# A two-layer selective scan with an expert block and a recurrence: a rewritten prologue, and two norms whose small arithmetic moves from the vector engine to the Pool engine

## The chip, the cores and the metric

The kernel runs on one core of a Trainium2 chip. Its time is device time in microseconds (us), from runs that are repeated; one further execution was recorded by the hardware profiler, and every duration below comes from that one. The engines are PE (matmul), DVE (vector), ACT (activations), POOL (general purpose), and SP, which here only issues DMAs. All data are float32.

## The reference, cut to what matters

The input is `x` of 4096 tokens by 256 features. Four parts follow one another; the first and third are sequential in the tokens.

```
xn = layernorm(x)
for i in 0, 1:                                   # two selective-scan layers
    n  = rmsnorm(xn) * norm_w[i]
    xc, z = split(n @ Win[i].T)                  # 512 channels each
    xc = silu(causal_conv(xc, conv_w[i], 4 taps) + conv_b[i])
    dt, B, C = split(xc @ Wx[i].T, [64, 16, 16])
    delta = softplus(dt @ Wdt[i].T + bdt[i])
    h[t] = exp(delta*A)*h[t-1] + delta*xc*B      # 512 channels x 16 states
    y = sum over states(h*C) + Dp*xc
    xn = xn + (y * silu(z)) @ Wout[i].T
s = xn;  x = x + s * silu(ffn(layernorm(x)))     # one expert, 256-512-256
xn = layernorm(x)                                # the second norm
x = x + rnn(xn) * silu(experts(xn))              # tanh recurrence, 8 experts
```

## The kernel before, in words

The tokens are cut into 8 chunks of 512. One layer on one chunk is a unit; the 16 units are ordered so that layer 1 of a chunk follows layer 0 of the next one. A unit is one slot of 64 steps. A step holds one scan instruction on DVE (line 1414) over 128 rows (32 channels by 4 states) and 512 tokens; two steps make a pair, for which DVE first forms the scan's input (`bx`, line 1402). ACT makes the decay factors ahead of each scan (`PA`, line 1310, three buffers), PE spreads `u = delta*xc` over the states (`UX`, line 904), POOL multiplies the results by `C` (`ring`, line 1740, which reads and writes 128x1024 elements) and saves the last column (`carry`, line 1737), and PE sums over the states (`PY`, line 916). `ring` has 18 places, so DVE cannot run far ahead of POOL and PE.

Beside this each slot prepares the next unit's input and does one chunk's share of the norms, the expert blocks and the output sums. `slot_jobs` lists the PE jobs of a slot in order; a planner gives them steps, and the other engines are written with labels that count these steps ("after step 13"). Every engine runs its instructions strictly in its written order and waits on semaphores.

The layernorm of the input (ln1) is done for chunk 0 in the prologue and for chunks 1 to 7 in the slots 0, 2, ..., 12. DVE takes mean and variance (lines 1435 and 1438). Then come, on arrays of 128x4: variance plus eps on DVE (1440), a power of -1/2 on POOL (1757), three DVE instructions (1443, 1445, 1447) that make the second variance, which the first layer's rms norm needs, again a power on POOL, and three DVE instructions (1450, 1451, 1454) for scale and bias. ACT applies them with eight instructions (1148). The second layernorm (ln2), in the slots 3, 5, ..., 15, has one DVE instruction ahead of its power (1502) and one behind it (1506), then four on ACT. Its eighth chunk is done after the slots.

The prologue makes the first unit's scan input with nothing beside it: PE transposes the normed chunk (twice, as two scalings of it are wanted), then four tiles of the projection `x` (line 811), four tiles of the convolution, as four matmuls each with diagonal weights (`cdiag`), one ACT instruction for silu over all four tiles between two loads of activation tables, the projection `dbc` to dt, B and C, and two tiles of `delta`. ACT copies each result out of the two PSUM banks `PD`. softplus is relu plus log(1+exp(-|v|)); POOL adds its halves and multiplies by `xc`. SP stores B and C to DRAM and reads them back spread over the partitions (`brep`, `crep`), and spreads delta (`dx`).

Of the kernel before, what the change touches and what calls it, by code (L numbers as in the profile page):

```python
# [100 lines left out]
def slot_jobs(s):  # L101
# [39 lines left out]
    if post is None:  # L141
# [8 lines left out]
PROLOGUE = ([("trn", 0, d) for d in range(DT)] + [("trr", 0, d) for d in range(DT)] + [("x", 0, m) for m in range(ET)]  # L150
            + [("cv", 0, m) for m in range(ET)] + [("dbc", 0)] + [("dl", 0, m) for m in range(2)])
# [128 lines left out]
VEC = [("norm_w", NL * DT), ("conv_b", NL * ET), ("f1b", MF), ("bi", DT), ("bh", DT), ("h1b", NCH * MH)]  # L280
# [4 lines left out]
def build(nc, a, out, x1_d, x2_d, g_d, g2_d, xi_d, bc_d):  # L285
    with ExitStack() as top:
# [41 lines left out]
        sm = sb(top, "sm", [P, 15, NT])  # L328
        xi_st = p3[:].rearrange("p t d -> p (t d)").rearrange("p (m n) -> p m n", m=DT)
# [70 lines left out]
        q_mul, q_ok, x2_mul, ln2_two, bias_half = sem("q_mul"), sem("q_ok"), sem("x2_mul"), sem("ln2_two"), sem("bias_half")  # L400
        late_tanh, back_hi, back_lo, back_last = sem("late_tanh"), sem("back_hi"), sem("back_lo"), sem("back_last")
# [69 lines left out]
        def _(sp):  # L471
# [226 lines left out]
            for dst, name in ((ident, "ident"), (vecT, "vecT")):  # L698
                sp.dma_start(dst[:], a[name]).then_inc(w_in[0], 16)
            load_winx(0)  # L700
            load_cdiag(0)
            load_wx(0)
            sp.dma_start(acol[:], a["acol"]).then_inc(acol_in, 16)
            load_wdt(0)
# [7 lines left out]
            for h in range(2):  # L712
                load_b(0, h)
            for h in range(2):
                load_c(0, h)
            widen_delta(0)
            widen_delta(1)
            for s in range(NU):
                upto = pace(beside(s))
                for ct in range(NCT):  # L720
                    upto(4 * ct + 3)
                    if NCT * s + ct + 2 < NCT * NU:
                        widen_delta(NCT * s + ct + 2)
                if s + 1 < NU:
                    for h in range(2):
                        load_b(s + 1, h)
                    for h in range(2):
                        load_c(s + 1, h)
# [55 lines left out]
        def _(pe):  # L784
# [44 lines left out]
            def job(s, name):  # L829
# [29 lines left out]
                if kind == "dbc":  # L859
                    wait(pe, "xc_ok", n + 1)  # L860
# [74 lines left out]
            for name in PROLOGUE:  # L935
                straight(job(-1, name))
            pe.wait_ge(w_in[1], 16 * 4)
            widen_u(0)
            widen_u(1)
            for s in range(NU):  # L940
# [144 lines left out]
        def _(act):  # L1085
# [11 lines left out]
            def hist(unit):  # L1097
                if unit:
# [215 lines left out]
            straight(ln1_apply(0, 0))  # L1314
            act.wait_ge(w_in[0], 16 * 2)
            for name in PROLOGUE:
                evict(name)
                if name == ("trr", 0, DT - 1):
                    act.wait_ge(acol_in, 16)
                    act.activation(acol[:].rearrange("p l q -> p (l q)"), acol[:].rearrange("p l q -> p (l q)"), ACT.Exp).then_inc(S["acol_ok"], 1)  # L1320
                if name == ("cv", 0, ET - 1):
                    silu_x(0)
# [69 lines left out]
        def _(dve):  # L1392
# [37 lines left out]
            def ln1_stats(c, at):  # L1430
                yield at
                dve.wait_ge(x_in, 16 * (c + 1))
                wait(dve, "ln1_ok", 2 * NT * c)
                for t in range(NT):
# [4 lines left out]
                wait(dve, "ln1_mv", NT * (c + 1))  # L1439
                dve.tensor_scalar(sm[:, 0, :], mv1[:, :, 1], EPS, None, ALU.add).then_inc(S["ln1_eps"], 1)  # L1440
                yield at + 4
                wait(dve, "ln1_pow", c + 1)
                dve.tensor_tensor(sm[:, 2, :], sm[:, 1, :], sm[:, 1, :], ALU.mult).then_inc(S["ln1_t1"], 1)
                wait(dve, "ln1_t1", c + 1)
                dve.tensor_tensor(sm[:, 13, :], sm[:, 2, :], mv1[:, :, 1], ALU.mult).then_inc(S["ln1_t2"], 1)
                wait(dve, "ln1_t2", c + 1)
                dve.tensor_scalar(sm[:, 14, :], sm[:, 13, :], EPS, None, ALU.add).then_inc(S["ln1_t3"], 1)
                yield at + 8
                wait(dve, "ln1_pow2", c + 1)
                dve.tensor_tensor(sm[:, 5, :], sm[:, 1, :], sm[:, 4, :], ALU.mult).then_inc(S["ln1_sc"], 1)  # L1450
                dve.scalar_tensor_tensor(out=sm[:, 6, :], in0=mv1[:, :, 0], scalar=-1.0, in1=sm[:, 1, :], op0=ALU.mult,
                                         op1=ALU.mult).then_inc(S["ln1_nb"], 1)
                wait(dve, "ln1_sc", c + 1)
                dve.scalar_tensor_tensor(out=sm[:, 7, :], in0=mv1[:, :, 0], scalar=-1.0, in1=sm[:, 5, :], op0=ALU.mult,
                                         op1=ALU.mult).then_inc(S["ln1_nb"], 1)
# [14 lines left out]
            def first_sum(s, unit):  # L1470
                c = chunk(unit)
                for h in range(2):
                    yield end(s, ("out", unit, h))
                    wait(dve, "ln1_ok", 2 * NT * c + NT)
# [15 lines left out]
            def third_sum(c, at):  # L1490
# [4 lines left out]
                wait(dve, "x2_ok", c + 1)  # L1495
                for t in range(NT):
# [4 lines left out]
                wait(dve, "ln2_mv", NT * (c + 1))  # L1501
# [356 lines left out]
```

## Time and profile before

| | us |
|---|---|
| median of 3 runs | 2219.49 (2219.03 to 2221.04) |
| the profiled execution | 2217.13 |
| its span, first to last instruction | 2215.3 |
| DVE busy | 2003.5 (90%) |
| PE, POOL, ACT busy | 1832.1, 1503.1, 1408.3 |
| first scan starts | 63.48 |

Rows of a timeline give the start of an instruction or of a merged run of like ones, its length, the engine and line, what is written from what, how many, and in brackets how long the engine had been idle and what ended that. The rows themselves stand below.

### The profile page before, as it was taken

The numbers are of one execution on the slowest core, as the hardware profiler recorded it, in microseconds if no ns is written. First come the engines' busy times: TensorE is split into PE (matmuls) and PEld (weight loads), VectorE is DVE, ScalarE is ACT, GpSimd is POOL, SyncE is SP. The second block draws the span as 40 slices with busy tenths as digits, with TensorE's granted clock in tenths as the row PEclk, the third lists the DMA queues.
The fourth block names the chain that finished last, engine by engine and source line by source line (L and its number), as shares of the span: only waits on it lengthen the run. The fifth ranks groups of instructions, "written<-read, shape, count | busy, mean of one in ns | idle before, by whom it ended". The sixth has DMA issues, their size and how long they took to land. (4 is left out here: it accounts for less than half of the span.)

```text
span 2215.3 us, 24879 instructions
## 1 busy us (share of the span) xinstructions
PE 1832.1 (83%) x6578; PEld 876.5 (40%) x6578; DVE 2003.5 (90%) x1995; ACT 1408.3 (64%) x2167; POOL 1503.1 (68%) x1190
## 2 busy tenths in 40 slices
PE   5697768889797888889797888978897898866896
PEld 2344323434343344434344344433433344332475
DVE  0899999999999989998999989999999999999756
ACT  3666658657675766757686676767677576756431
POOL 0668787867777667776777677776777677676600
PEclk9899979999999999989999999999999999987899
DMA  3324233433335242343434233352324323143352
GB/s 116 82 60 115 59 99 76 147 83 107 100 81 161 56 141 63 105 144 91 118 87 146 71 119 88 80 172 72 113 67 137 110 63 96 30 131 93 114 182 96
DMA packets 110792, 225.47 MB, mean 102 GB/s; under 512 B 10478, under 2 KB 30702, under 8 KB 108860
## 3 DMA queue, kind: packets, MB, share of 16 engines
q1 hardware_dynamic: 110652, 223.87, 35.3%
q8 instruction: 56, 0.92, 0.2%
q14 instruction: 84, 0.69, 0.1%
HBM read 131.03 MB, written 25.69 MB: 71 GB/s over the span
## 5 line engine op out<-in xcount | busy, mean ns | idle before, releaser
L1414 DVE TENSOR_TENSOR_SCAN ring<-PA,carry,bx 128x512 f32<-128x512 f32 x1024 | 1258.6, 1271 | 90.0 <-ACT PA L1310 78.5
L1740 POOL TENSOR_TENSOR ring<-ring,crep 128x1024 f32<-128x1024 f32 x512 | 1208.3, 2360 | 40.9
L1310 ACT ACTIVATE PA<-dx,acol 128x512 f32<-128x512 f32 x1024 | 690.4, 687 | 493.0 <-DVE ring L1414 446.7
L1402 DVE TENSOR_TENSOR bx<-UX,brep 128x1024 f32<-128x1024 f32 x512 | 617.2, 1208 | 56.0 <-PE UX L904 55.9
L1737 POOL COPY carry<-ring 128x2 f32<-128x2 f32 x512 | 108.0, 211 | 416.0 <-DVE ring L1414 404.5
L904 PE MATMUL UX<-u,sel 128*128 128x512 f32 x512 | 283.3, 638 | 59.8 <-POOL u L1728 39.5
L916 PE MATMUL PY<-ring,gather 128*32 128x512 f32 x2048 | 270.5, 650 | 61.7 <-POOL ring L1740 61.7
L811 PE MATMUL PD<-xc,cdiag 128*128 128x512 f32 x512 | 245.5, 615 | 32.9 <-ACT xc L1212 29.0
L822 PE MATMUL PD<-w,hid 128*128 128x256 f32 x704 | 185.0, 402 | 0.0
L904 PEld LDWEIGHTS UX<-u,sel 128*128 128x128 f32 x512 | 95.1, 200 | 200.9 <-issue 158.3
L811 PE MATMUL PD<-xT,w 128*128 128x512 f32 x352 | 164.6, 603 | 9.8 <-ACT hid L1234 4.9
L811 PEld LDWEIGHTS PD<-xc,cdiag 128*128 128x128 f32 x512 | 98.6, 196 | 167.4 <-issue 167.4
L811 PE MATMUL PD<-xrT,winz 128*128 128x512 f32 x256 | 129.3, 630 | 38.7 <-ACT zs L1201 17.9
L822 PEld LDWEIGHTS PD<-w,hid 128*128 128x128 f32 x704 | 142.6, 203 | 40.1 <-issue 19.8
L811 PE MATMUL PD<-xrT,winx 128*128 128x512 f32 x256 | 132.2, 642 | 22.9 <-ACT xc L1205 12.1
L822 PE MATMUL PD<-woutT,zs 128*128 128x256 f32 x480 | 117.0, 397 | 34.9 <-DVE zs L1420 25.0
L1087 ACT ACT_TABLE_LOAD x112 | 143.7, 1283 | 2.8 <-PEq L1848 0.7
L1747 POOL TENSOR_TENSOR delta<-delta,soft 128x512 f32<-128x512 f32 x64 | 81.4, 1271 | 94.3 <-ACT soft L1144 94.3
L916 PEld LDWEIGHTS PY<-ring,gather 128*32 128x32 f32 x2048 | 55.9, 114 | 223.4 <-issue 137.1
L822 PEld LDWEIGHTS PD<-woutT,zs 128*128 128x128 f32 x480 | 94.3, 199 | 64.8 <-DVE zs L1420 29.5
L811 PEld LDWEIGHTS PD<-xT,w 128*128 128x128 f32 x352 | 66.4, 192 | 97.3 <-issue 76.9
L811 PEld LDWEIGHTS PD<-xrT,winz 128*128 128x128 f32 x256 | 48.5, 200 | 107.9 <-issue 107.4
(147 smaller groups left out, 1715.8 us busy)
## 6 DMA issues: line engine op xcount, KB each, us to landing
dx<-delta SPq DMA_DIRECT2D x256, 256.0 KB, 3.7
brep<-bc_d SPq DMA_DIRECT2D x64, 256.0 KB, 3.2
crep<-bc_d SPq DMA_DIRECT2D x64, 256.0 KB, 3.1
cdiag<-in_cdiag SPq DMA_DIRECT2D x14, 1024.0 KB, 6.6
p<-in_L_attn_x SPq DMA_DIRECT2D x16, 512.0 KB, 6.7
w<-in_h1w SPq DMA_DIRECT2D x16, 512.0 KB, 5.0
w<-in_h2w SPq DMA_DIRECT2D x16, 512.0 KB, 6.3
winx<-in_winT SPq DMA_DIRECT2D x14, 512.0 KB, 4.8
```

Source lines behind the costliest of these rows:

```text
L811: mm = pe.matmul(bank[0:n], w, x, start=(i == 0), stop=(i == len(parts) - 1))
L822: mm = pe.matmul(bank[:, j * DM:(j + 1) * DM], w, x, start=(i == 0), stop=(i == len(parts(t)) - 1))
L904: pe.matmul(UX[:, k % 2, :], sel[:, q, :], u[:, et % 2, :], start=True, stop=True).then_inc(S["ux_ok"], 1)
L916: mm = pe.matmul(PY[CH * q:CH * q + CH, :], gather[:], ring[:, g % RING, :], start=False, stop=True, tile_position=(0, CH * q), skip_group ...
L1087: act.preload_act_table_set(name)
L1310: act.activation(PA[:, g % 3, :], dx[:, k % 3, :], ACT.Exp, scale=acol[:, layer(s), i:i + 1]).then_inc(S["a_ok"], 1)
L1402: dve.tensor_tensor(bx[:, pair % 3], UX[:, k % 2, :].unsqueeze(1).broadcast_to([P, 2, TC]), brep[:, h:h + 2, :], ALU.mult).then_inc(S["bx_ ...
L1414: dve.tensor_tensor_scan(ring[:, g % RING, :], PA[:, g % 3, :], bx[:, g // 2 % 3, g % 2, :], carry[:, layer(s), i:i + 1], ALU.mult, ALU.ad ...
L1737: pool.tensor_copy(carry[:, layer(s), 2 * p:2 * p + 2], ring[:, g:g + 2, TC - 1:TC].rearrange("p a b -> p (a b)")).then_inc(S["keep"], 1)
L1740: pool.tensor_tensor(ring[:, g:g + 2, :], ring[:, g:g + 2, :], crep[:, h:h + 2, :], ALU.mult).then_inc(S["mul"], 1)
L1747: pool.tensor_tensor(own, own, soft[:, e % 2, :], ALU.add).then_inc(S["delta_ok"], 1)
```

## The change

Three things are changed. First, all arithmetic of both norms behind mean and variance, except for the eighth ln2, is issued by POOL: eps, the squares, the powers, and the biases, the latter as a product with a negated mean that POOL makes itself (`mneg`).

Second, the prologue. ACT scales the copy for the rms norm first and the plain one second; PE transposes token tile by token tile as they come. Three of the four convolution tiles are computed on DVE, one `tensor_scalar` and three `scalar_tensor_tensor` each with weights from `vecT`; only the fourth is on PE. silu is applied per tile. The transposes of the plain copy (`trn`) move behind the two delta tiles. The first add of softplus and the first `u` are made by DVE and not by POOL.

Third, SP's order: `cdiag` is loaded after the small weights, and each slot's first spreading of delta is issued between the two halves of `brep`.

```diff
-PROLOGUE = ([("trn", 0, d) for d in range(DT)] + [("trr", 0, d) for d in range(DT)] + [("x", 0, m) for m in range(ET)]
-            + [("cv", 0, m) for m in range(ET)] + [("dbc", 0)] + [("dl", 0, m) for m in range(2)])
+PROLOGUE = ([("trr", 0, d) for d in range(DT)] + [("x", 0, m) for m in range(ET)] + [("cv", 0, ET - 1), ("dbc", 0)]
+            + [("dl", 0, m) for m in range(2)] + [("trn", 0, d) for d in range(DT)])
...
             for h in range(2):
                 load_b(0, h)
+                widen_delta(h)
             for h in range(2):
                 load_c(0, h)
-            widen_delta(0)
-            widen_delta(1)
+            widen_delta(2)
...
+            banks = [open_job(("trr", 0, d)) for d in range(DT)]
+            for t in range(NT):
+                wait(pe, "ln1_ok", t + 1)
+                for d in range(DT):
+                    mm = pe.transpose(banks[d][:, t * P:(t + 1) * P], p2[:, t, d * P:(d + 1) * P], ident[:])
+                    if t == NT - 1:
+                        close(mm, ("trr", 0, d))
+            for m in range(ET):
+                straight(job(-1, ("x", 0, m)))
+            straight(job(-1, ("cv", 0, ET - 1)))
+            pe.wait_ge(wx_in, 16)
+            bank = open_job(("dbc", 0))
+            for k in range(ET):
+                if k < ET - 1:
+                    pe.wait_ge(xc_first, k + 1)
+                else:
+                    job_taken(pe, ("cv", 0, ET - 1))
+                mm = pe.matmul(bank[0:RDBC], wxT[:, k, :], xc[:, xslot(0, k), :], start=(k == 0), stop=(k == ET - 1))
...
+            wait(act, "ln1_nb", 1)
+            scale_rows(p2, p3, sm[:, 5, :], sm[:, 7, :], "ln1_ok")
+            wait(act, "ln1_nb", 2)
+            scale_rows(xn[:, 0], p3, sm[:, 1, :], sm[:, 6, :], "ln1_ok")
...
+            evict(("x", 0, 0))
+            load_set(SILU)
+            evict(("x", 0, 1))
+            first_silu(0)
+            evict(("x", 0, 2))
+            evict(("x", 0, 3))
+            for m in (1, 2):
+                first_silu(m)
...
-                dve.tensor_scalar(sm[:, 12, :], mv2[:, :, 1], EPS, None, ALU.add).then_inc(S["ln2_eps"], 1)
-                yield at + 6
-                wait(dve, "ln2_pow", c + 1)
-                wait(dve, "ln2_ok", NT * c)
-                dve.scalar_tensor_tensor(out=sm[:, 11, :], in0=mv2[:, :, 0], scalar=-1.0, in1=sm[:, 3, :], op0=ALU.mult,
-                                         op1=ALU.mult).then_inc(S["ln2_nb"], 1)
...
+            for m in range(ET - 1):
+                job_taken(dve, ("x", 0, m))
+                own = xc[:, xslot(0, m), :]
+                dve.tensor_scalar(own, xc0[:, m, 0:TC], vec("conv_w", KC * m), vec("conv_b", m), ALU.mult, ALU.add).then_inc(conv_ok, 1)
+                for k in range(1, KC):
+                    dve.wait_ge(conv_ok, KC * m + k)
+                    dve.scalar_tensor_tensor(out=own, in0=xc0[:, m, k:k + TC], scalar=vec("conv_w", KC * m + k), in1=own, op0=ALU.mult,
+                                             op1=ALU.add).then_inc(conv_ok, 1)
...
+            def ln1_scales(c):
+                wait(pool, "ln1_pow", c + 1)
+                pool.tensor_tensor(sm[:, 2, :], sm[:, 1, :], sm[:, 1, :], ALU.mult).then_inc(S["ln1_t1"], 1)
...
+            def ln2_root(c):
+                wait(pool, "ln2_mv", NT * (c + 1))
+                wait(pool, "ln2_ok", NT * c)
+                pool.tensor_scalar(sm[:, 12, :], mv2[:, :, 1], EPS, None, ALU.add).then_inc(S["ln2_eps"], 1)
+                pool.tensor_scalar(mneg2[:], mv2[:, :, 0], -1.0, None, ALU.mult).then_inc(ln2_neg, 1)
+                root(3, 12, "ln2_eps", "ln2_pow", c + 1)
+                wait(pool, "ln2_pow", c + 1)
+                pool.wait_ge(ln2_neg, c + 1)
+                pool.tensor_tensor(sm[:, 11, :], mneg2[:], sm[:, 3, :], ALU.mult).then_inc(S["ln2_nb"], 1)
```

On PE, the prologue before, from its first transposes to the first `UX`:

```order
L803 MATMUL PD<-ident,xn 128x128 x8
L803 MATMUL PD<-ident,p 128x128 x8
L811 MATMUL PD<-xrT,winx 128x512 x8
L811 MATMUL PD<-xc,cdiag 128x512 x16
L811 MATMUL PD<-xc,wxT 96x512 x4
L811 MATMUL PD<-dbc,wdtT 128x512 x2
L904 MATMUL UX<-u,sel 128x512 x2
```

The same stretch of PE in the changed kernel, whose line numbers differ:

```order
L944 MATMUL PD<-ident,p 128x128 x8
L816 MATMUL PD<-xrT,winx 128x512 x8
L816 MATMUL PD<-xc,cdiag 128x512 x4
L957 MATMUL PD<-xc,wxT 96x512 x4
L816 MATMUL PD<-dbc,wdtT 128x512 x2
L808 MATMUL PD<-ident,xn 128x128 x4
L909 MATMUL UX<-u,sel 128x512 x2
L808 MATMUL PD<-ident,xn 128x128 x4
```

Twelve of sixteen convolution matmuls are gone, and the transposes of `xn` stand on both sides of the first two `UX`.

POOL before, in slot 2 around the second power of ln1, where `delta` and `u` are the softplus sum and the scan's drive:

```order
L1740 TENSOR_TENSOR ring<-ring,crep 128x1024
L1757 TENSOR_TENSOR sm<-sm,mhalf 128x4
L1747 TENSOR_TENSOR delta<-delta,soft 128x512
L1728 TENSOR_TENSOR u<-delta,xc 128x512
L1737 COPY carry<-ring 128x2
```

The same place of POOL in the changed kernel:

```order
L1786 TENSOR_TENSOR ring<-ring,crep 128x1024
L1813 TENSOR_TENSOR sm<-sm 128x4
L1815 TENSOR_TENSOR sm<-sm,mv 128x4
L1817 TENSOR_SCALAR sm<-sm 128x4
L1803 TENSOR_TENSOR sm<-sm,mhalf 128x4
L1820 TENSOR_TENSOR sm<-sm 128x4
L1821 TENSOR_SCALAR mneg<-mv 128x4
L1824 TENSOR_TENSOR sm<-mneg,sm 128x4
L1825 TENSOR_TENSOR sm<-mneg,sm 128x4
L1793 TENSOR_TENSOR delta<-delta,soft 128x512
L1774 TENSOR_TENSOR u<-delta,xc 128x512
L1783 COPY carry<-ring 128x2
```

Seven small instructions now stand beside the power, ahead of the same `delta`, `u` and `carry`; an eighth, eps, stands with the first power two pairs earlier.

## Rows read from the trace of the kernel before

**Rows 1.** Waits of DVE: total us, times, longest.

```profile
DVE ring L1414 <- ACT PA L1310: 78.5, 81, 7.3
DVE bx L1402 <- PE UX L904: 55.9, 20, 40.0
```

**Rows 2.** Timeline of the prologue: start, length, engine, line, what from what.

```profile
6.31 0.36 DVE L1438 BATCH_NORM_AGGREGATE mv<-st 128x2 f32<-128x6 f32 x4
...
7.03 1.01 POOL L1757 TENSOR_TENSOR sm<-sm,mhalf 128x4 f32<-128x4 f32 x1 [6.59 <-DVE sm L1440]
...
10.22 2.07 ACT L1148 ACTIVATE xn<-p,sm 128x256 f32<-128x256 f32 x4 [8.20 <-DVE sm L1454]
...
19.07 7.11 PE L811 MATMUL PD<-xrT,winx 128*128 128x512 f32 x16 [0.82 <-ACT xrT L1223]
...
21.07 0.59 ACT L1205 COPY xc<-PD 128x512 f32<-128x512 f32 x1 [1.80 <-PE PD L811]
...
26.02 13.90 PE L811 MATMUL PD<-xc,cdiag 128*128 128x512 f32 x32
...
43.98 6.17 PE L811 MATMUL PD<-xc,wxT 128*96 128x512 f32 x8 [4.06 <-ACT xc L1113]
...
50.18 0.58 ACT L1228 COPY dbc<-PD 96x512 f32<-96x512 f32 x1 [4.96 <-PE PD L811]
```

**Rows 3.** Timeline of POOL and DVE in slot 15, around ln2's bias.

```profile
2007.93 2.34 POOL L1740 TENSOR_TENSOR ring<-ring,crep 128x1024 f32<-128x1024 f32 x1
...
2008.10 2.19 DVE L1506 SCALAR_TENSOR_TENSOR sm<-mv,sm 128x4 f32<-128x4 f32 x1
2010.21 1.21 DVE L1402 TENSOR_TENSOR bx<-UX,brep 128x1024 f32<-128x1024 f32 x1
```

**Rows 4.** Timeline of POOL and DVE in slot 12, around ln1's scale.

```profile
1604.45 2.36 POOL L1740 TENSOR_TENSOR ring<-ring,crep 128x1024 f32<-128x1024 f32 x1
...
1605.01 1.82 DVE L1450 TENSOR_TENSOR sm<-sm 128x4 f32<-128x4 f32 x1
...
1607.04 0.69 DVE L1468 TENSOR_TENSOR xn<-xn,PD 128x512 f32<-128x512 f32 x1
...
1611.29 0.19 POOL L1737 COPY carry<-ring 128x2 f32<-128x2 f32 x1 [1.90 <-DVE ring L1414]
```

**Rows 5.** DVE's instructions grouped by line: busy us, mean ns of one.

```profile
L1506 DVE SCALAR_TENSOR_TENSOR sm<-mv,sm 128x4 f32<-128x4 f32 x7 | 15.3, 2190 | 0.0
L1450 DVE TENSOR_TENSOR sm<-sm 128x4 f32<-128x4 f32 x8 | 11.2, 1399 | 1.1 <-POOL sm L1757 1.1
...
L1494 DVE TENSOR_TENSOR p<-p 128x1024 f32<-128x1024 f32 x7 | 8.4, 1206 | 0.0
...
L1629 DVE SCALAR_TENSOR_TENSOR zs<-zs,hid 128x512 f32<-128x512 f32 x8 | 5.5, 682 | 0.0
...
L1502 DVE TENSOR_SCALAR sm<-mv 128x4 f32<-128x4 f32 x7 | 5.3, 764 | 0.2
...
L1445 DVE TENSOR_TENSOR sm<-sm,mv 128x4 f32<-128x4 f32 x8 | 1.3, 162 | 0.3
```

**Rows 6.** The page's costliest groups, a small one of POOL: busy us, mean ns.

```profile
L1737 POOL COPY carry<-ring 128x2 f32<-128x2 f32 x512 | 108.0, 211 | 416.0 <-DVE ring L1414 404.5
```

**Rows 7.** Stretch 45 to 50 us: PE, PEld, DVE, ACT, POOL busy, then PE clock.

```profile
45.00:50.00 5.00, 5.00 (x8) 1.50 (x6) 0.00 (x0) 0.23 (x1) 0.00 (x0) 0.60 0.00 0
```

**Rows 8.** Timeline from the projection `dbc` to the first scan.

```profile
52.42 2.49 SPq L487 DMA_DIRECT2D brep<-bc_d  x4
...
54.53 1.27 POOL L1747 TENSOR_TENSOR delta<-delta,soft 128x512 f32<-128x512 f32 x1 [44.80 <-ACT soft L1144]
...
57.54 1.25 SPq L481 DMA_DIRECT2D dx<-delta  x2
...
63.48 2.46 DVE L1414 TENSOR_TENSOR_SCAN ring<-PA,carry,bx 128x512 f32<-128x512 f32 x2 [1.66 <-ACT PA L1310]
```

**Rows 9.** The page's DMA issues: count, KB each, median us to landing.

```profile
dx<-delta SPq DMA_DIRECT2D x256, 256.0 KB, 3.7
```

More of the change, by code:

```diff
@@ L721, in _ @@
                     upto(4 * ct + 3)
-                    if NCT * s + ct + 2 < NCT * NU:
+                    if ct and NCT * s + ct + 2 < NCT * NU:
                         widen_delta(NCT * s + ct + 2)
@@ L859, in job @@
                 if kind == "dbc":
-                    wait(pe, "xc_ok", n + 1)
+                    wait(pe, "xc_ok", n)
                     pe.wait_ge(wx_in, 16 * layer_loads(n))
@@ L934, in _ @@
             wait(pe, "setup", N_CLEARED)
-            for name in PROLOGUE:
-                straight(job(-1, name))
+            banks = [open_job(("trr", 0, d)) for d in range(DT)]
[16 more added lines that the diff above has]
+                mm = pe.matmul(bank[0:RDBC], wxT[:, k, :], xc[:, xslot(0, k), :], start=(k == 0), stop=(k == ET - 1))
+            close(mm, ("dbc", 0))
+            for m in range(2):
+                straight(job(-1, ("dl", 0, m)))
+            straight(job(-1, ("trn", 0, 0)))
             pe.wait_ge(w_in[1], 16 * 4)
@@ L1313, in _, with first_silu @@
             wait(act, "setup", N_CLEARED)
-            straight(ln1_apply(0, 0))
+            wait(act, "ln1_nb", 1)
+            scale_rows(p2, p3, sm[:, 5, :], sm[:, 7, :], "ln1_ok")
+            wait(act, "ln1_nb", 2)
+            scale_rows(xn[:, 0], p3, sm[:, 1, :], sm[:, 6, :], "ln1_ok")
             act.wait_ge(w_in[0], 16 * 2)
[L1316 to L1322, printed above, removed]
+            for d in range(DT):
+                evict(("trr", 0, d))
+            act.wait_ge(acol_in, 16)
+            act.activation(acol[:].rearrange("p l q -> p (l q)"), acol[:].rearrange("p l q -> p (l q)"), ACT.Exp).then_inc(S["acol_ok"], 1)
+            def first_silu(m):
+                own = xc[:, xslot(0, m), :]
+                act.wait_ge(conv_ok, KC * (m + 1))
+                act.activation(own, own, ACT.Silu).then_inc(xc_first, 1)
+            evict(("x", 0, 0))
[6 more added lines that the diff above has]
+                first_silu(m)
+            name = ("cv", 0, ET - 1)
+            ins = act.activation(xc[:, xslot(0, ET - 1), :], bank_of(name), ACT.Silu, bias=vec("conv_b", ET - 1))
+            take(ins, name)
+            keep_raw(0)
+            load_set(EXP_LN)
+            evict(("dbc", 0))
+            for m in range(2):
+                evict(("dl", 0, m))
+            for d in range(DT):
+                evict(("trn", 0, d))
             wait(act, "setup", SETUP)
@@ L1433, in ln1_stats @@
                 wait(dve, "ln1_ok", 2 * NT * c)
+                wait(dve, "ln1_nb", 2 * c)
                 for t in range(NT):
@@ L1473, in first_sum @@
                     yield end(s, ("out", unit, h))
-                    wait(dve, "ln1_ok", 2 * NT * c + NT)
+                    wait(dve, "ln1_ok", 2 * NT * c + NT if c else 2 * NT)
                     for d in range(DT):
@@ L1495, in third_sum @@
                 wait(dve, "x2_ok", c + 1)
+                wait(dve, "ln2_nb", c)
                 for t in range(NT):
@@ L1532, in _ @@
             wait(dve, "setup", SETUP)
+            wait(dve, "relu_ok", 1)
+            wait(dve, "log_ok", 1)
+            dve.tensor_tensor(delta[:, 0, :], delta[:, 0, :], soft[:, 0, :], ALU.add).then_inc(S["delta_ok"], 1)
+            wait(dve, "delta_ok", 1)
+            job_taken(dve, ("cv", 0, ET - 1))
+            dve.tensor_tensor(u[:, 0, :], delta[:, 0, :], xc[:, xslot(0, 0), :], ALU.mult).then_inc(S["u_ok"], 1)
             bx_pair(0)
@@ L1725, in make_u @@
                 wait(pool, "delta_ok", e + 1)
-                wait(pool, "xc_ok", s + 1)
+                wait(pool, "xc_ok", s)
                 wait(pool, "ux_ok", 4 * (e - 1))
@@ L1778, in roots @@
                     yield end(s, ("out", s - 1, 1), 9)
-                    root(3, 12, "ln2_eps", "ln2_pow", post + 1)
+                    ln2_root(post)
             wait(pool, "setup", N_CLEARED)
-            ln1_roots(0)
-            add_log(0)
-            make_u(0)
+            ln1_root(0)
+            ln1_scales(0)
+            wait(pool, "u_ok", 1)
             add_log(1)
```

61 lines of the change are left out of this document (34 added, 27 removed).

## The prediction, made blind

> **What bounds the kernel now.** I read the page first: DVE is busy for 90% of the span, and its scans and their inputs are the bulk of it. The waits of DVE come next [rows 1]. Its longest, 40.0 us for the first `UX`, is the prologue; the 78.5 us for decay factors are 81 short waits spread over the slots. So two things set the time: a prologue that ends with the first scan at 63.48 us [rows 8], and behind it DVE's queue, in which each microsecond taken out comes off the time as long as the other engines keep up.
>
> The timeline of the prologue [rows 2] is one chain: mean and variance, small arithmetic, scaling on ACT, transposes, projection, convolution, silu, `dbc`. Thirteen us of it are convolution matmuls.
>
> Then I looked for DVE instructions that are long for their size. The group by line [rows 5] shows three: L1506, L1450 and L1502 work on 128x4 elements and take 2.19, 1.40 and 0.76 us in the mean, where L1445, as small, takes 0.16. The timeline says why. In slot 15 POOL multiplies `ring` from 2007.93 to 2010.27, and L1506 starts at 2008.10 and ends at 2010.29 [rows 3]; in slot 12 POOL's product ends at 1606.81 and L1450 ends at 1606.83 [rows 4]. Both small ones finish with POOL's instruction, and so do all seven L1506 and six of the eight L1450. The scans and `bx`, with one input in PSUM, run beside the same products at their usual length. These waits don't stand among the waits of DVE, since they lie inside the instruction.
>
> The Trainium skill's page "SBUF — State Buffer", section "SBUF: two separate sides", gives the mechanism: DVE's instructions with two SBUF inputs or in a two-port mode and POOL's instructions share a port pair, which the first holds for its whole length while the other is blocked. The trace agrees, by the ends just named. By that rule a small instruction moved to POOL leaves the blocked time behind; if the 2.19 us were a price of the instruction itself, it would move along (the last rival).
>
> **The change part by part. The prologue.** Mean and variance end at 6.67 us [rows 2]. Up to ACT's first scaling POOL now runs seven small instructions and two powers one after the other. For a small one I take 0.27 us from start to start: `carry`'s 0.21 [rows 6] and some 0.06 to the next; for a power 1.01 and 0.06 [rows 2]. With 0.15 of handing over that is 6.67 + 0.15 + 7 x 0.27 + 2 x 1.07 = 10.9, against 10.22 before: 0.7 later. No row shows a POOL multiplication of this size. Its bounds are L1445's 0.16 on DVE and the power's 1.01; `carry` is the nearest in engine and size, and the upper bound would cost 5.6 us here.
>
> ACT then scales twice for 2.07 and is free at 15.0. PE's transposes lie beside the second scaling, so only two copies to SBUF are left, some 0.65 each: the projection starts at 16.35 instead of 19.07. It takes 6.95 (19.07 to 26.02). The fourth tile is copied some 1.0 later (0.26 of handing over, 0.59 for the copy [rows 2]), one convolution tile costs 13.90 / 4 = 3.47, and four `dbc` matmuls at the projection's 0.43 per record another 3.47, then 0.85 to `dbc` in SBUF: 32.1, against 50.76. The three tiles on DVE are 12 passes at some 0.70 (L1629's 0.68 [rows 5]), 8.4 us from about 19; they end near 27.5, ahead of PE's third `dbc` matmul at 29.5. The per-tile silus and both table loads lie beside the projection and the last tile. Without that cover, up to 2 us.
>
> PE's clock is the doubt. In 45 to 50 us, after 4 us of rest, the granted clock is 0.60, mostly the 1.2 and not the 2.4 GHz level [rows 7], and the eight records of `dbc` take 6.17 instead of 3.47 [rows 2]: 2.7 lost. That drop goes away, since PE is now busy up to `dbc`. But the projection may begin at the lower level, as PE has rested nearly 3 us and done little before, and lose as much. I take half, 1.3, with 0 and 2.7 as ends: 33.4 us.
>
> From `dbc` to the first scan it was 63.48 - 50.76 = 12.7 us. POOL started the sum of softplus 3.8 after `dbc` and took 1.27; SP was busy with `brep` and `crep` and issued `dx` only 6.8 after it [rows 8]. Now DVE adds in 0.68 and SP issues `dx` at once, 4.4 after `dbc`; 3.7 later it has landed [rows 9]. What is late next is the second half of `brep`, issued behind `dx` at 5.1 to 6.3 and landing near 9.5 (a transfer of the same size), whose `bx` ends at 10.7. So 2.0 less, between 3 (all lands early) and 0 (by my count at half clock the second transposes of `xn` end at 10.4, and their copy stands on ACT ahead of the first decay factor).
>
> First scan: 33.4 + 10.7 = 44.1. **The prologue gives 19.4**, between 14 and 22.
>
> **The slots.** In slots 2 to 12 DVE loses seven small instructions each. From L1450's start to the next instruction is 2.03 [rows 4], three at 0.16 [rows 5] stand two pairs earlier, and eps costs some 0.08: 2.58 x 6 = **15.5**. In slot 0 nothing was blocked; seven short ones make **1.0**. In slots 3 to 15 L1506 cost 2010.21 - 2008.10 = 2.11 [rows 3], and L1502 0.76 less 0.11 of overlap: 2.76 x 7 = **19.3**. What stands next on DVE, `bx` or the sum into `xn`, has a PSUM input and isn't blocked. ACT waits for L1506's result ahead of its ln2 scaling, and PE behind that, so these move up with DVE rather than become the next wait.
>
> POOL pays. In an even slot it gets eight small ones more, 2.2 us. Part lies in waits that it had for DVE; I count 1.5 us by which `delta`, `u` and the products of pairs 2 to 4 are later. Before, POOL stood idle for 1.90 ahead of pair 5's product [rows 4] and then gained on DVE with each pair, and PE's sums of these products are due only when `ring` comes round, some 8 us after the seventh. So I cost it at nothing; beyond some 2.7 us more, DVE would wait for each further microsecond. In an odd slot three small ones more, in a stretch where POOL waits for scans.
>
> **The sum:** 19.4 + 1.0 + 15.5 + 19.3 = 55.2. The profiled execution's own 2217.1 becomes 2161.9; the median of the runs is 2.4 above that execution, so 2164.
>
> **The rivals.** *POOL's small instructions cost what its power costs* (0.8 more each). The prologue loses 5.6, and in six even slots POOL is 6.4 later, which makes DVE wait for the 3.7 beyond the slack: 22. Gain 27, 2192. For it: the power, of the same size on the same engine, takes 1.01; against it: `carry`'s 0.21.
>
> *The blocking moves.* DVE keeps fourteen whole-chunk sums with all operands in SBUF (L1494 and its like). None is blocked now: 1.21 us each [rows 5]. If POOL, later than before, is in a product when they start, each waits up to 2.2: 14 x 2.2 = 31 back, 2195. Against it: they stand directly behind a scan for which POOL itself waits, and in odd slots, while the longer POOL chain is in even ones.
>
> *DVE wasn't the bound.* The 78.5 us of waits for decay factors [rows 1] show ACT late at times. If the freed time only lengthens these waits, the prologue's 19.4 alone remains: 2200. Against it: ACT itself waited for DVE's result here.
>
> *Slower: the price moves along.* If a small instruction on POOL waits for the other engine as it did on DVE, about 2.2 us each, eight in an even slot make POOL 15.4 later, 12.7 of it beyond the slack: 76 in six slots, three in each odd slot some 3 beyond POOL's rest: 23, and 13 in the prologue. 112 lost against 55 gained: 2276. It decides from about 1.5 us per instruction. Against it: only DVE's rare all-SBUF instructions could hold POOL up.
>
> **How the numbers follow.** The forecast, with its own range 2150 to 2178 (prologue 14 to 22, slots 28 to 45), gets 0.72; POOL's instructions like the power 0.09; the blocking moves 0.06; only the prologue 0.06; slower 0.03; still more gained (PE's and ACT's short waits in odd slots go too) 0.04. The range 2150 to 2192 takes in the first two and leaves out 0.19. A change under 0.2%, 4.4 us, can't be told from none by these runs. Faster by more than that: 0.95; within it 0.02, as a loss would have to cancel a gain by chance; slower 0.03.
>
> **What would show it.** The first scan near 44 us; the start of `x` near 16.4 and its granted clock; `dbc` in eight records of 0.43. No 128x4 instruction of DVE longer than 0.2 in the slots, and L1494's group still at 1.21. POOL's small instructions near 0.2. Waits of DVE for `PA` and `UX` no longer than before outside the prologue. The forecast is wrong if POOL's small ones exceed 0.6, if DVE waits for `PY` in even slots, or if the first scan starts after 49.

## The result and the profile after

The changed kernel took 2142.73 us in the median of four runs (2136.63 to 2145.39), the kernel before 2219.26 beside it: the ratio is 0.9652, with a 95% interval of 0.9628 to 0.9676. It is 76.5 us faster. The prediction was 2164, with a range of 2150 to 2192, so the gain was larger than the range allowed. The profiled execution took 2144.36, its span 2142.6.

Busy times, shares and instructions by the page:

```profile
PE 1801.3 (84%) x6554; PEld 866.9 (40%) x6554; DVE 1973.3 (92%) x1939; ACT 1406.1 (66%) x2166; POOL 1517.5 (71%) x1273
```

DVE is busy for 30 us less, though it has taken over twelve passes of convolution. The waits of DVE, in the columns of [rows 1] (total us, times, longest):

```profile
DVE ring L1467 <- ACT PA L1339: 66.6, 74, 7.8
DVE bx L1455 <- PE UX L909: 12.5, 10, 3.9
DVE bx L1455 <- DMA brep<-bc_d: 2.5, 1, 2.5
```

The 40.0 us for the first `UX` are gone with the old prologue, but the waits for decay factors fell as well, by 12, and those for `UX` outside the prologue from 15.9 to 11.1. The prediction had left all of these as they were.

The prologue, to be laid beside [rows 2] and [rows 8]:

```profile
11.31 2.07 ACT L1177 ACTIVATE p<-p,sm 128x256 f32<-128x256 f32 x4 [9.31 <-POOL sm L1824]
...
16.60 9.28 PE L816 MATMUL PD<-xrT,winx 128*128 128x512 f32 x16 [2.47 <-ACT xrT L1252]
...
24.48 2.33 DVE L1566 SCALAR_TENSOR_TENSOR xc<-xc,vecT 128x512 f32<-128x512 f32 x3
...
30.26 3.60 PE L957 MATMUL PD<-xc,wxT 128*96 128x512 f32 x8
33.89 0.58 ACT L1257 COPY dbc<-PD 96x512 f32<-96x512 f32 x1 [1.36 <-PE PD L957]
...
38.96 0.69 DVE L1578 TENSOR_TENSOR u<-delta,xc 128x512 f32<-128x512 f32 x1
...
44.70 1.22 DVE L1455 TENSOR_TENSOR bx<-UX,brep 128x1024 f32<-128x1024 f32 x1 [2.48 <-DMA brep<-bc_d]
45.84 2.45 DVE L1467 TENSOR_TENSOR_SCAN ring<-PA,carry,bx 128x512 f32<-128x512 f32 x2
```

The first scan starts at 45.84 and not at 63.48. `x` takes 9.28 instead of 7.11: its first five records start 0.85 to 0.98 apart and the others 0.43. `dbc` takes 3.60 instead of 6.17, and last comes the second `bx`, which waits 2.48 for the half of `brep` issued behind `dx`.

POOL's and DVE's small instructions, grouped by line (busy us, mean ns of one), beside [rows 5]:

```profile
L1803 POOL TENSOR_TENSOR sm<-sm,mhalf 128x4 f32<-128x4 f32 x32 | 33.1, 1036 | 17.4 <-DVE sm L1628 8.7 <-DVE sm L1499 7.4
L1821 POOL TENSOR_SCALAR mneg<-mv 128x4 f32<-128x4 f32 x8 | 1.9, 243 | 0.7
...
L1815 POOL TENSOR_TENSOR sm<-sm,mv 128x4 f32<-128x4 f32 x8 | 1.6, 202 | 0.6
```
```profile
L1531 DVE TENSOR_TENSOR p<-p 128x1024 f32<-128x1024 f32 x7 | 8.6, 1223 | 0.0
...
L1499 DVE TENSOR_SCALAR sm<-sm 128x4 f32<-128x4 f32 x8 | 1.3, 159 | 0.0
```

A multiplication of 128x4 costs POOL 0.20 us, the power still 1.04. DVE has no long 128x4 instruction left, and its whole-chunk sums are no longer than before.

**Where the time went.** From first scan to first scan, the six even slots 2 to 12 are 13.6 shorter in sum (forecast 15.5), slot 0 is 0.6 shorter (1.0) and the first scan 17.6 earlier (19.4). The seven odd slots, forecast at 19.3, are 43.1 shorter. The slots 1 and 14 and the stretch behind the last scan are 2.2 longer, which makes 72.7 between the two profiled executions. Slot 3, before and after (the busy times are those of PE, PEld, DVE, ACT and POOL, then PE's granted clock):

```profile
427.37:561.07 133.70, 115.60 (x390) 51.74 (x383) 123.01 (x116) 88.22 (x129) 94.09 (x74) 0.91 0.40 118
```
```profile
408.06:536.34 128.28, 113.54 (x390) 51.27 (x383) 120.01 (x114) 88.08 (x129) 94.71 (x77) 0.94 0.41 122
```

DVE is busy for 3.0 us less, which the forecast had as 2.8. But the slot is 5.4 shorter: 2.4 us of DVE's waits went too. They stood at two places. The first, in the timeline of slot 3 before, is pair 4, which holds the scans 8 and 9 (pairs and scans are counted from 0). SP issues this pair's `dx` behind five loads, the last of which is `bias`:

```profile
434.86 0.85 SPq L530 DMA_DIRECT2D bias<-in_h2b  x1
435.81 0.55 SPq L481 DMA_DIRECT2D dx<-delta  x1
```
```profile
443.00 1.30 ACT L1310 ACTIVATE PA<-dx,acol 128x512 f32<-128x512 f32 x2 [3.42 <-DMA dx<-delta]
```
```profile
443.72 2.46 DVE L1414 TENSOR_TENSOR_SCAN ring<-PA,carry,bx 128x512 f32<-128x512 f32 x2 [1.77 <-ACT PA L1310]
```

ACT waited for the spread delta, and DVE for ACT. The six odd slots 3 to 13 have 1.77, 1.63, 1.22, 1.64, 2.06 and 2.25 there, together 10.6; after, none. The second place is pair 13, where DVE's `bx` waited for `UX` (0.79 in slot 3, 6.0 in the six slots):

```profile
476.14 2.08 ACT L1148 ACTIVATE p<-p,sm 128x256 f32<-128x256 f32 x4 [2.90 <-DVE sm L1506]
```
```profile
479.55 3.43 PE L811 MATMUL PD<-xc,cdiag 128*128 128x512 f32 x4 [4.89 <-ACT xc L1212]
482.81 1.02 PE L904 MATMUL UX<-u,sel 128*128 128x512 f32 x2
```
```profile
483.88 1.23 DVE L1402 TENSOR_TENSOR bx<-UX,brep 128x1024 f32<-128x1024 f32 x1 [0.79 <-PE UX L904]
```

ACT stands still for the ln2 bias. The copy that PE wants is behind it in ACT's order, PE rests for 4.89, four matmul records then take 3.43 at a granted clock of 0.57, and `UX` is behind these on PE. In the changed kernel (slot 5) the same place reads:

```profile
704.00 3.47 PE L816 MATMUL PD<-xc,cdiag 128*128 128x512 f32 x4 [3.04 <-ACT xc L1241]
707.31 1.02 PE L909 MATMUL UX<-u,sel 128*128 128x512 f32 x2
```
```profile
708.37 1.22 DVE L1455 TENSOR_TENSOR bx<-UX,brep 128x1024 f32<-128x1024 f32 x1
```

PE still rests, for 3.04, and the records behind the rest are still long (granted clock 0.55), but early enough for DVE.

### The profile page after: what moved, and what is told of

Its sections match the earlier page's. It is cut to its first block and busy times, and to the rows that moved or that the text cites. A ratio compares the mean times of both kernels' runs of the same rounds, so it can differ in the third digit from the quotient of the medians.

```text
span 2142.6 us, 24878 instructions
## 1 busy us (share of the span) xinstructions
PE 1801.3 (84%) x6554; PEld 866.9 (40%) x6554; DVE 1973.3 (92%) x1939; ACT 1406.1 (66%) x2166; POOL 1517.5 (71%) x1273
## 5 line engine op out<-in xcount | busy, mean ns | idle before, releaser
L909 PE MATMUL UX<-u,sel 128*128 128x512 f32 x512 | 279.0, 628 | 61.9 <-POOL u L1774 34.8
L816 PE MATMUL PD<-xc,cdiag 128*128 128x512 f32 x488 | 231.8, 609 | 22.1 <-ACT xc L1241 18.2
L816 PEld LDWEIGHTS PD<-xc,cdiag 128*128 128x128 f32 x488 | 92.7, 194 | 144.8 <-issue 144.8
```

Source lines behind the costliest of these rows:

```text
L816: mm = pe.matmul(bank[0:n], w, x, start=(i == 0), stop=(i == len(parts) - 1))
L909: pe.matmul(UX[:, k % 2, :], sel[:, q, :], u[:, et % 2, :], start=True, stop=True).then_inc(S["ux_ok"], 1)
```

## The experiments

The changed kernel's own runs spread over some us, so a difference of a few us is read from runs on one chip, or not at all.

**The parts, one at a time.** First SP's order, put into the kernel before:

```diff
-                    if NCT * s + ct + 2 < NCT * NU:
+                    if ct and NCT * s + ct + 2 < NCT * NU:
...
                         load_b(s + 1, h)
+                    widen_delta(NCT * (s + 1) + 2)
```

> The kernel before with one thing of the change: in every slot SP issues the spreading of delta for the scans 8 to 11 of the next slot between brep and crep instead of after the loads of the next chunk. Theory A (the gain that the prediction missed in the odd slots is mostly this): DVE's waits ahead of scan 8 in the slots 3 to 13, 1.77, 1.63, 1.22, 1.63, 2.05 and 2.25, together 10.6 us, go, and the time is 2206 to 2210. Rival B (the missed gain comes from ACT no longer waiting for ln2's bias, and scan 8 would wait for something else): less than 3 us of gain, 2216 or more.

Measured: 2199.33, ratio 0.9908 (0.9891 to 0.9926), 20.3 faster. A's mechanism is there (no wait ahead of scan 8 is left), but its number was too small. By the profile the first scan is 1.1 earlier, the odd slots are 14.7 and the even ones 5.3 shorter. In the even ones the 0.6 that DVE waited for `UX` at pair 9 went away in the slots 4 to 10; in the odd ones the wait at pair 13 grew to 9.9 in sum and that behind the last burst fell by 3. So the edit is worth more than the 10.6 that it takes out, and the waits behind that place moved with it; what moved them was not taken further apart.

The same lines taken out of the changed kernel:

```diff
-                    if ct and NCT * s + ct + 2 < NCT * NU:
+                    if NCT * s + ct + 2 < NCT * NU:
...
-                    widen_delta(NCT * (s + 1) + 2)
```

> The changed kernel with that same spreading of delta put back to its old place in SP's order, everything else as changed. Theory A: the waits ahead of scan 8 in six odd slots come back, some 10 us slower, about 2153. Rival B: no change, 2141 to 2145.

Measured: 2154.16, 0.9697 (0.9675 to 0.9718), 11.4 slower. As A has it: the waits ahead of scan 8 are back, 11.9 in six slots. B falls.

ln2's two instructions back on DVE in the changed kernel:

```diff
+                dve.tensor_scalar(sm[:, 12, :], mv2[:, :, 1], EPS, None, ALU.add).then_inc(S["ln2_eps"], 1)
+                yield at + 6
+                wait(dve, "ln2_pow", c + 1)
+                dve.scalar_tensor_tensor(out=sm[:, 11, :], in0=mv2[:, :, 0], scalar=-1.0, in1=sm[:, 3, :], ...)
...
-                    ln2_root(post)
+                    root(3, 12, "ln2_eps", "ln2_pow", post + 1)
```

> The changed kernel with ln2's two small instructions back on DVE for the chunks 0 to 6, the power alone on POOL. If only DVE's own time counts (as the prediction costed it, 2.76 to 2.95 per odd slot): 19 to 21 us slower, about 2163. Theory B (ACT's wait for the bias also makes PE late and leaves PE at the lower clock, and DVE then waits for UX about 0.8 at pair 13 in six slots, 6.0 us in all, and more in the slots 9 and 13): 25 to 30 us slower, 2168 to 2173. Rival (POOL's doing it costs as much as DVE's): under 10 us slower.

Measured: 2174.65, 0.9794 (0.9777 to 0.9810), 31.9 slower, beyond even B's upper end. Pair 13's waits are back with 9.6 in six slots.

ln1's seven, for the chunks 1 to 7:

```diff
+                if c:
+                    dve.tensor_scalar(sm[:, 0, :], mv1[:, :, 1], EPS, None, ALU.add).then_inc(S["ln1_eps"], 1)
...
-                    ln1_root(chunk(head))
+                    root(1, 0, "ln1_eps", "ln1_pow", chunk(head) + 1)
...
-                    ln1_scales(chunk(head))
+                    root(4, 14, "ln1_t3", "ln1_pow2", chunk(head) + 1)
```

> The changed kernel with ln1's seven small instructions back on DVE for the chunks 1 to 7, the powers on POOL, the prologue as changed. By the prediction's terms 15.5 for the slots 2 to 12 and 1.0 for slot 0: 16.5 us slower, about 2159. The trace of the changed kernel shows 13.6 and 0.6 there: 14.2 slower, 2157, of which 15.8 is DVE's own time and the rest a wait for UX at pair 9 that is 1.4 longer in two slots and gone in two others. Rival (the price moved to POOL): under 5 us slower.

Measured: 2158.14, 0.9719 (0.9702 to 0.9735), 15.4 slower, 1.1 less than the prediction's term.

The new prologue alone, as the changed kernel with the last three edits together:

> The kernel before with the new prologue alone (chunk 0's norm on POOL, three convolution tiles on DVE, the new order on all engines up to the first scan); in the slots both norms and SP's order as before. If the prologue's 17.6 us (first scan at 45.8 instead of 63.5) are kept to the end: 2200 to 2204. If the slots take some of it back, as the earlier start could move DMAs: over 2208.

Measured: 2200.90, 0.9915 (0.9899 to 0.9932), 17.8 faster, so by the median nothing is given back in the slots. The profiled execution was the slowest of the four, 2207.68, and its slots are 7.2 longer than before's; no other execution was recorded.

| part | forecast | measured alone |
|---|---|---|
| prologue (added to before) | 19.4 | 17.8 |
| ln1 (taken from after) | 16.5 | 15.4 |
| ln2 (taken from after) | 19.3 | 31.9 |
| SP's order in the slots (taken from after) | 0 | 11.4 |
| sum | 55.2 | 76.5 |

The sum meets the 76.5 of the result more closely than runs that spread this far can promise. The three lower parts hang on the changed kernel's median, 2142.73 at a ratio of 0.9652; run again on another chip it was 2147.29 at 0.9677, from which each would be some 5 us smaller. The traces, which don't hang on it, bear the sizes out: beside the changed kernel, the seven odd slots are 29.5 longer with ln2 on DVE and 13.0 longer with SP's old order, and the even slots 2 to 12 are 15.1 longer with ln1 on DVE. The parts also depend on the order of edits: SP's is worth 20.3 as the first.

**Why ln2 costs 32 and not 19.** Here DVE stays free and only ACT waits as long as before:

```diff
-            def ln2_apply(c, at):
+            def ln2_apply(c, at, s):
                 yield at
+                wait(act, "scan", NG * s + 23)
```

> The changed kernel, in which ACT, ahead of ln2's scaling in the slots 3 to 15, waits until 23 scans of the slot are done, which is when DVE's bias came before; DVE stays free of both instructions. Theory B (part of the 32 us that ln2 on DVE costs is ACT standing still, PE behind it resting and running at the lower clock, and DVE waiting for UX at pair 13): 6 to 11 us slower, 2149 to 2154, waits of 0.8 to 2.0 at pair 13 are back. Rival (the cost is all in the length of DVE's own instructions): within 1.5 us of the changed kernel.

Measured: 2169.16, 0.9775 (0.9759 to 0.9791), 26.4 slower, far over B's range. ACT, PE and DVE in slot 3:

```profile
455.39 2.07 ACT L1177 ACTIVATE p<-p,sm 128x256 f32<-128x256 f32 x4 [3.11 <-DVE ring L1468]
```
```profile
458.79 3.70 PE L816 MATMUL PD<-xc,cdiag 128*128 128x512 f32 x4 [6.22 <-ACT xc L1242]
462.32 1.02 PE L909 MATMUL UX<-u,sel 128*128 128x512 f32 x2
```
```profile
463.38 1.23 DVE L1456 TENSOR_TENSOR bx<-UX,brep 128x1024 f32<-128x1024 f32 x1 [2.84 <-PE UX L909]
```

The slot takes 131.62 and so nearly the 131.87 that it takes with ln2 on DVE: what DVE was spared, it waits for `UX`. Pair 13's waits are 18.0 in six slots, with 0.43 more per slot for a decay factor. The edit holds ACT a little longer than DVE's bias did: 3.11 against 2.90, and PE rests for 6.22 in each of the six slots against 4.46 to 6.01 with ln2 on DVE. So 26.4 is rather too much for ACT's wait alone.

The counterpart: DVE runs both instructions at their old places into an array that nobody reads, and ACT uses POOL's values.

```diff
+                dve.tensor_scalar(scr[:, 0, :], mv2[:, :, 1], EPS, None, ALU.add)
+                yield at + 6
+                wait(dve, "ln2_pow", c + 1)
+                dve.scalar_tensor_tensor(out=scr[:, 1, :], in0=mv2[:, :, 0], scalar=-1.0, in1=sm[:, 3, :], ...)
```

> The changed kernel, in which DVE runs ln2's two old small instructions as well, at their old places and into an array that nobody reads; the values that ACT uses still come from POOL, so ACT does not wait for them. The run in which ACT alone stands still cost 26 us and both together 32. If DVE's blocked time costs what the prediction counted, 2.76 in each of seven odd slots: 19 us slower, 2162, and the two prices overlap. Rival (a later DVE is taken up by waits that it has anyway behind that place): less than 8 us, under 2151.

Measured: 2156.26, 0.9680 (0.9659 to 0.9701), on a chip where the kernel before took 2225.43, so this left open whether the price is 6 or 14. The instructions are as long as ever:

```profile
L1544 DVE SCALAR_TENSOR_TENSOR scr<-mv,sm 128x4 f32<-128x4 f32 x7 | 15.4, 2197 | 0.0
...
L1541 DVE TENSOR_SCALAR scr<-mv 128x4 f32<-128x4 f32 x7 | 5.4, 768 | 0.2
```

Next, ln2 on DVE once more, and one number in ACT's order:

```diff
-                    yield from ln2_apply(post, end(s, ("out", s - 1, 1), 4 + 9))
+                    yield from ln2_apply(post, end(s, ("out", s - 1, 1), 4 + 9 + 3))
```

> The changed kernel with ln2's two instructions back on DVE, as in the run at 2174.7, and one number changed: ACT applies ln2 three steps later, behind the copies that PE waits for, so it finds the bias made. If PE's rest and lower clock behind the waiting ACT are most of ln2's price: the waits for UX at pair 13 are gone, and the time falls to 2155 to 2165, that is to DVE's own blocked time. Rival (DVE's blocked time is the price): 2172 or more.

Measured: 2160.91 on that same chip, 0.9711 (0.9694 to 0.9728): 13.7 less than with ACT in its old place, 18 by the ratios. No wait at pair 13 is left. Three steps on ACT give back about half of what moving ln2 to POOL gave.

Four kernels on one chip settled the sizes: the changed kernel, it with the last diff alone, it with the diff of the unread array, and it with the last diff and ln2 on DVE:

> The changed kernel unaltered, on the same chip as the next three, so that they can be compared with it directly: 2137 to 2146, or some 0.3% more where the kernel before is at 2225 instead of 2219.

> The changed kernel with ACT's ln2 scaling three steps later, behind the copies that PE waits for, ln2 on POOL. PE's rest of 3.0 us ahead of the second convolution tile and its matmuls at the lower clock behind it go, but no wait of DVE stands behind them in the changed kernel: 0 to 6 us faster than the changed kernel beside it. It is what the run after the next is compared with.

> ln2's two old small instructions on DVE again, into an array that nobody reads, beside the changed kernel on one chip. If DVE's own blocked time is worth what the prediction counted: 19 us over the changed kernel. If the waits behind that place take up most of it: 5 to 8. The profiles say 20.8 us more of DVE's busy time in the odd slots and some 6 us less of its waits there: 14.

> ln2's two instructions on DVE and ACT's scaling three steps later, beside the kernel that has only the latter. With ACT no longer waiting, the difference is the price of DVE's own blocked time in this order: the same as between the run before and the changed kernel, 10 to 19 us; under 5 us if it is hidden.

Measured: 2147.29 (2137.76 to 2159.36), 2135.78 (2133.97 to 2136.76), 2155.37 and 2153.95; ratios 0.9677, 0.9622 (0.9610 to 0.9634), 0.9715 and 0.9705 (0.9692 to 0.9717). Three things follow. DVE's blocked time by itself is worth 8.1 us in the changed kernel's order by the medians, and 12.0 between the two profiled executions; the changed kernel's spread leaves anything from 2 to 15 open. It is worth 18.2 where ACT never waits, close to the 19.3 of the forecast. ACT's late start is worth 26.4 over the result's median, and both together 31.9: they overlap. The traces show it without the medians: beside the changed kernel, the six odd slots 3 to 13 are 11.2 longer with DVE blocked alone, 24.6 with ACT late alone, and 27.4 with both, since DVE waits while ACT and PE are late. And the three steps on ACT alone make the changed kernel 11.5 faster beside it (6.7 by the ratio of the result), where I expected 6 at most, and its runs agree within 2.8 us instead of 21.6. PE in slot 5 of that kernel:

```profile
696.48 1.96 PE L816 MATMUL PD<-xc,cdiag 128*128 128x512 f32 x4 [1.41 <-ACT xc L1241]
698.28 1.02 PE L909 MATMUL UX<-u,sel 128*128 128x512 f32 x2
```

The rest is 1.41 instead of 3.04, and the four records behind it take 1.96 instead of 3.47, at a granted clock of 1.00 instead of 0.55.

**Is 2.19 us a price or a wait?** In the kernel before, the bias instruction three times in a row:

```diff
                 dve.scalar_tensor_tensor(out=sm[:, 11, :], ...).then_inc(S["ln2_nb"], 1)
+                for k in range(2):
+                    dve.scalar_tensor_tensor(out=scr[:, k, :], in0=mv2[:, :, 0], scalar=-1.0, in1=sm[:, 3, :], ...)
```

> The kernel before, where DVE issues ln2's bias instruction three times in a row instead of once, twice into an array that nobody reads. Theory L (the 2.19 us are the wait for POOL's product, which ends once): the first is 2.2 long, the second and third about 0.16 each, unless POOL begins its next instruction; 2 to 4 us slower in seven slots, 2222 to 2224. Rival (2.19 is the price of this instruction): all three 2.2 long, 14 x 2.2 = 31 us slower, 2250.

Measured: 2220.75, 1.0003 (0.9992 to 1.0013): no slower that could be told, where 2 to 4 had been expected. POOL and DVE in slot 3:

```profile
478.67 2.34 POOL L1743 TENSOR_TENSOR ring<-ring,crep 128x1024 f32<-128x1024 f32 x1
478.83 2.19 DVE L1507 SCALAR_TENSOR_TENSOR sm<-mv,sm 128x4 f32<-128x4 f32 x1
480.95 0.22 DVE L1510 SCALAR_TENSOR_TENSOR scr<-mv,sm 128x4 f32<-128x4 f32 x2
481.10 1.21 DVE L1403 TENSOR_TENSOR bx<-UX,brep 128x1024 f32<-128x1024 f32 x1
```

The first takes 2.19 and ends at 481.02, with POOL's product at 481.01; the two behind it take 0.22 together. Theory L holds: it waits for POOL's product, once, inside the instruction. The rule of the Trainium skill's page "SBUF — State Buffer", section "SBUF: two separate sides", that the later one is blocked until the first is through, agrees with these three lengths.

**Versions that beat both.** The two gelu bursts of an odd slot on ACT, behind which DVE waits longest, go into a lane of their own ahead of the jobs:

```diff
-                lanes = [pace(norms(s)), pace(jobs(s)), pace(bursts(s))]
+                lanes = [pace(norms(s)), pace(gelus(s)), pace(jobs(s)), pace(bursts(s))]
...
+                        yield after(s, name, 1 if name[2] == 3 else 3)
+                        gelu(name[1], name[2] // 4)
```

> The changed kernel with ACT's two gelu bursts of an odd slot (two table loads and one activation, 4.5 us together) moved: the first ahead of the softplus that stood before it, the second two decay factors later. In the changed kernel DVE waits 2.9 and 0.5 behind the first and 2.4 behind the second, in six or seven slots. If three decay factors made ahead cover a burst that starts right behind one: the first wait becomes about 0.6 and the second less than 0.5, 25 to 35 us faster, 2108 to 2118. Rival (the waits move to other operands, as softplus and PE's next matmuls come later): less than 8 us, over 2135.

Measured: 2139.18, 0.9634 (0.9618 to 0.9650): 3.6 faster, so the rival. The second burst's waits are gone (12.9 in six slots, now 0). The first's are unchanged, and ACT's timeline in slot 5 says why:

```profile
743.37 1.28 ACT L1113 ACT_TABLE_LOAD   x1
744.66 1.91 ACT L1220 ACTIVATE hid<-hid 128x2048 f32<-128x2048 f32 x1
746.59 1.28 ACT L1113 ACT_TABLE_LOAD   x1
747.88 0.60 ACT L1167 ACTIVATE delta<-PD 128x512 f32<-128x512 f32 x1
...
750.20 0.67 ACT L1343 ACTIVATE PA<-dx,acol 128x512 f32<-128x512 f32 x1
```

The softplus that I had moved behind the burst still stands ahead of the next decay factor: burst and softplus changed places, and the factor is as late. The odd slots 3 to 13 are 8.9 shorter, but the first two slots are 3.6 longer, 2.4 of it in waits for `UX`. The edit does not touch these two; slot 0 takes 124.8 to 128.1 in the traces of the other kernels.

All moves together (the first gelu burst back in its place, the second two factors later as above, ACT's three steps for ln2, and its second scaling of ln1 four steps later), and the same without the prologue's moves. These are: both halves of `brep` go ahead of `dx`, and 14 matmuls ahead of the first transposes and four behind them, whose results nobody reads, keep PE busy:

```diff
-                widen_delta(h)
+            for h in range(2):
+                widen_delta(h)
...
+            for n in range(14):
+                pe.matmul(UX[:, 0, 0:DM], ident[:], p3[:, n % NT, :], start=True, stop=True)
...
+                yield at + (4 if c > 1 else 0)
                 scale_rows(p2, p3, sm[:, 5, :], sm[:, 7, :], "ln1_ok")
```

> The changed kernel with moves only, no work taken away: ACT applies ln2 three steps later and the second scaling of ln1 four steps later, both behind copies that PE waits for; the second gelu burst of an odd slot two decay factors later; in the prologue both halves of brep are issued ahead of dx, and 18 idle matmuls before and behind the first transposes keep PE busy up to the projection. The prologue should give 4 us (2.1 from five projection matmuls at 0.43 instead of 0.85, 2 from the second bx's wait of 2.48), the burst's wait 6 x 2.4, z's matmuls at the lower clock some 4: 2118 to 2125. Rival (gains in a slot are eaten by other waits, as with the gelu bursts before): 2130 to 2138.

> The same moves in the slots, with the prologue as in the changed kernel: what the run with all moves has less than this one is the prologue's part, 4 us by the sum of its two terms, nothing if the first scan is held by the decay factors instead.

Measured: 2127.00 (2125.14 to 2127.33) and 2127.96 (2123.61 to 2132.15), both 0.9553 of the kernel before (intervals to 0.9570 and 0.9576). Both beat the changed kernel, by 1% in the ratios, but fall short of the sum. The prologue's part is 3.4 at the first scan (42.94 against 46.32) and 1.0 in the medians, which these runs can't tell from nothing. With the idle matmuls all 16 records of the projection are 0.43 apart. DVE's waits in the first of the two:

```profile
DVE ring L1478 <- ACT PA L1350: 62.2, 78, 6.7
...
DVE bx L1466 <- PE UX L910: 9.6, 6, 4.7
```

What is left are the first gelu burst (20.3 in six slots) and single waits in the slots 0, 14 and 15.

## Why the prediction missed

The direction and the parts inside DVE were right; two steps failed, and both lie off DVE.

- **SP's order in the slots had no term.** The front of this document names it as the third part of the change, and the prediction costed it only in the prologue. In the trace of before, ACT waited for `dx` in six odd slots (3.42 in slot 3), and DVE's waits behind that, 10.6 together, were among the "81 short waits" that [rows 1] sums and that I did not take apart. That `dx` was issued behind five loads, two for the next norm and three of an expert's weights and bias, and landed after 7.2 in slot 3 and 6.5 to 7.4 in the others, instead of the usual 3.7 [rows 9]. Missed: 11.4 (13.0 in the odd slots of the traces), or 20.3 as an edit by itself.
- **"These move up with DVE rather than become the next wait."** This is where ln2's term failed. ACT and PE did move up, but the prediction gave that no price. ACT's wait made PE rest for 4.9 us and run at a granted clock of 0.57 behind it, and DVE paid again at pair 13. The term was 19.3; the part measured 31.9 (29.5 in the odd slots of the traces). DVE's own blocked time, 2.19 of [rows 3] in each slot, was read rightly: it is worth 18.2 where ACT doesn't wait.
- The prologue: 17.6 instead of 19.4. POOL's nine instructions ahead of the first scaling ended 0.4 later than counted, and the projection lost 2.2 (forecast 1.3, with 2.7 as the end): its first five records are as far apart as most of those of `dbc` before, in whose stretch the granted clock was 0.60 [rows 7], though the profile shows no clock under 1.00 here. `dbc` ran at a granted clock of 1.00, as argued. From `dbc` on 11.4 instead of 10.7, and what I named as late next, the second half of `brep`, was what came last.
- ln1: 15.4 for 16.5. POOL's small instructions at 0.20 to 0.24 ruled out the rival with the power's price and the slower one. DVE never waited for `PY` longer than before. For `UX` at pair 9 it waited 1.4 longer in the slots 4 and 6 and not at all in slot 8, where it had waited 0.6.
- *The blocking moves* didn't: 1.22 us for the whole-chunk sums against 1.21.
- *DVE wasn't the bound* was given 0.06 for the whole kernel. For the middle of the odd slots it holds as long as ACT comes late: the run with ACT's wait shows DVE's freed time turning into waits for `UX`. The case that came, more gained because the short waits of PE and ACT go too, had 0.04.

Not settled: of the 26.4 us of ACT's wait about 21 are found at two places of the odd slots. Some 3 more are other waits of DVE there, and the rest I have not traced.

## What to carry to other kernels

Take a sum of waits apart before leaving it as it is: list it by slot and step, and ask of each edit, a moved DMA too, which of these it touches. When an instruction that blocks its engine also feeds another engine, price both paths separately, by one run in which only the producer is held up and one in which only the consumer waits; here the two overlapped. And before moving work to another engine, try moving its consumer a few steps in its queue, behind what others wait for.

## What the runs showed of the hardware

After a rest of the same length PE comes back at either level. In the changed kernel the slots 4 and 8 are alike on ACT and POOL, and PE rests 2.74 and 2.75 ahead of `z`:

```profile
564.36 6.74 PE L816 MATMUL PD<-xrT,winz 128*128 128x512 f32 x8 [2.74 <-ACT zs L1230]
```
```profile
1062.78 3.67 PE L816 MATMUL PD<-xrT,winz 128*128 128x512 f32 x8 [2.75 <-ACT zs L1230]
```

The granted clock of the two stretches, in the column behind the busy times, is 0.54 and 1.00:

```profile
564.36:571.10 6.74, 6.74 (x9) 2.89 (x10) 5.62 (x5) 2.82 (x5) 5.57 (x5) 0.54 0.26 53
1062.78:1066.45 3.67, 3.67 (x9) 1.76 (x10) 3.67 (x4) 2.83 (x5) 3.47 (x3) 1.00 0.49 102
```

That is mostly the 1.2 GHz level in the one and 2.4 in the other, and DVE waits 2.0 us for `UX` in slot 4 and not in slot 8. The slots take 121.14 and 118.41, and the odd slots behind them 128.10 and 125.39. So one execution holds both kinds, and how many of each it draws moves its time. The Trainium skill's page "TensorE: Matmul & The Clock Gate", section "Part 1: The HAM clock gate (the "warmup" mystery)", says of a kernel's start that the number of slow matmuls there varies from run to run of one kernel. The two slots show such a difference within one execution. The three steps on ACT shorten one such rest in each odd slot, and that kernel's runs agree within 2.8 us instead of 21.6; that the shorter rest is why was not shown. The two kernels in which ACT comes late agree within 2.3 and 2.6 too.
